# The second-layer sweep of the diagonal chunks: eight products a chunk replaced by batches of seven per quad that share the banks of the row block's batches

## The diff under test

For row blocks b = 1 to 6, the diagonal chunks' layer-2 uses (four of them, in row block b+1) become two batches of layer 2 alone: "late" (six products) and "late_sums" (eight), laid between the uses of row block b-1. They add to the same banks as layer 2's batches of row block b, which therefore stay open over the turn; layer 2's folds ("late_combine") come after them, and layer 1's alone after the batches. The next row block's first batch waits for layer 2's folds. Five filling uses follow the late combine, where one came before the four uses and four between them. Mixes for the first late batch are made right after the turn's vector work. Row block 0 and row block 7 keep plain uses on the diagonal. The fold order and its waits are also changed, and the slots of a pair of chunks are chosen by the partner's slot.

```diff
@@ -52,7 +52,7 @@
 T_BUFFERS = 3
 TURN_LAG = 2
 FIRST_FILL = 7
-SECOND_FILL = 1
+LATE_FILL = 5
 LAST_FILL = 5
 KEPT_BLOCKS = 3
 X_LOADS = 2
...
@@ -63,12 +63,14 @@
 BANKS = 8
 ONE, KEPT, AGAIN, TURN = 3, 4, 5, 6
 D_BANK, E_BANK = (7, 1), (0, 2)
+STREAMS = ("use", "direct", "sums", "late", "late_sums")
 P1, P2, P4 = (0, 2), (1, 3), ((2, 3), (0, 1))
 P3, P5, P6, P7 = (1, 3), (3, 1), (0, 2), (2, 0)
 def make_plan(blocks, per_block):
+
...
@@ -139,14 +141,20 @@
         fill = fill_of(b)
         if b:
             fill_with(take(fill, FIRST_FILL))
-            if b > 1:
-                for c in chunks(b - 1):
-                    step("use", 2, KEPT, b - 2, c)
+            if b == 1:
+                kept = [("use", 2, KEPT, 0, c) for c in chunks(0)]
+                first = [take(fill, 1) for _ in kept]
+                fill = [use for n, one in enumerate(first) for use in (kept[n], *one)] + fill
+            else:
+                own = [c // BATCH for c in chunks(b - 1)][::BATCH]
+                kept = [("use", 2, KEPT, b - 2, c) for c in chunks(b - 1)]
+                for n, lates in enumerate(([("late", b - 1, own[0])], [("late", b - 1, own[1])], [],
+                                           [("late_sums", b - 1, own[0])])):
+                    fill_with([*lates, kept[n]])
                 end(2, KEPT, b - 2, False)
-                fill_with(take(fill, SECOND_FILL))
-            kept = [("use", 2, KEPT, b - 1, c) for c in chunks(b - 1)]
-            first = [take(fill, 1) for _ in kept]
-            fill = [use for n, one in enumerate(first) for use in (kept[n], *one)] + fill
+                step("late_sums", b - 1, own[1])
+                steps.append(("late_combine", b - 1))
+                fill_with(take(fill, LATE_FILL))
         batches = b * per_block // BATCH
         left = sum(use[0] == "use" for use in fill) - (LAST_FILL if b == last else 0)
         for n in range(batches):
...
@@ -157,6 +165,8 @@
         if batches:
             step("sums", b, batches - 1)
             steps.append(("combine", b))
+            if b == last:
+                steps.append(("late_combine", b))
         fill_with(fill)
         for j in (b + 1, b):
             if j < blocks:
...
@@ -215,7 +225,8 @@
             if uses[key][0] == n:
                 free.sort()
-                near = [abs(s - loads[load][2]) < 16 for _, s in free for load in load_of[n][-1:]]
+                partner = current.get(name(step, (chunk[0], chunk[1] ^ 1)))
+                near = [abs(s - loads[partner][2]) < 16 for _, s in free if partner is not None]
                 after, s = free.pop(near.index(True) if near else 0)
                 assert after <= n
                 count[s] += 1
...
@@ -261,16 +272,17 @@
     assert 2 * D == P and n_chunks == CHUNKS * BLOCKS
     plan = make_plan(BLOCKS, CHUNKS // BLOCKS)
-    streams = [step for step in plan if step[0] in ("use", "direct", "sums")]
+    streams = [step for step in plan if step[0] in STREAMS]
     loads, load_of = place_loads(streams, CHUNKS // BLOCKS)
     parts = place_banks(plan)
     turns = [step[1:] for step in plan if step[0] == "turn"]
     ones_turned = [n + 1 for n, (layer, _, _) in enumerate(turns) if layer == 1]
-    batches = [step[1:] for step in streams if step[0] == "direct"]
-
-    direct_done = [n + 1 for n, step in enumerate(streams) if step[0] == "direct"]
-    batch_done = [n + 1 for n, step in enumerate(streams) if step[0] == "sums"]
+
+    batches = [step for step in streams if step[0] in ("direct", "late")]
+
+    direct_done = [n + 1 for n, step in enumerate(streams) if step[0] in ("direct", "late")]
+    batch_done = [n + 1 for n, step in enumerate(streams) if step[0] in ("sums", "late_sums")]
     with ExitStack() as ctx:
         def sb(name, shape):
...
@@ -450,45 +463,57 @@
                                          first and k == 0, last and k == CHUNK_TILES - 1)
                 return mm
-            def direct(i, n, slots_of, first, last):
+            def direct(i, slots_of, first, last):
                 for u, s in enumerate(slots_of):
-                    c = n * BATCH + u
+                    tile = (batches[i][2] * BATCH + u) * CHUNK_TILES
                     for layer in range(2):
                         for k, where in enumerate((P1, P2)):
-                            product(D_BANK[layer], where[layer],
-                                    yz[:, layer, c * CHUNK_TILES + k, 0:QUARTER],
+                            product(D_BANK[layer], where[layer], yz[:, layer, tile + k, 0:QUARTER],
                                     slots[:, s, k, 0:COLS], first and u == 0,
-                                    last and u == BATCH - 1)
+                                    last[layer] and u == BATCH - 1)
                 pe.wait_ge(features_mixed, 4 * i + 4)
                 for layer in (1, 0):
                     for u, s in enumerate(slots_of):
                         mm = product(D_BANK[layer], P4[layer][u], mix_of(i, 3)[:, layer, u],
-                                     slots[:, s, 1, COLS:2 * COLS], first, last)
+                                     slots[:, s, 1, COLS:2 * COLS], first, last[layer])
                 return mm
-            def sums(i, slots_of, first, last):
+            def late(i, slots_of, last):
+
+                pe.wait_ge(features_mixed, 4 * i + 4)
+                for u, s in enumerate(slots_of):
+                    product(D_BANK[1], P4[1][u], mix_of(i, 3)[:, 1, u],
+                            slots[:, s, 1, COLS:2 * COLS], False, last)
+                for u, s in enumerate(slots_of):
+                    tile = (batches[i][2] * BATCH + u) * CHUNK_TILES
+                    for k, where in enumerate((P1, P2)):
+                        mm = product(D_BANK[1], where[1], yz[:, 1, tile + k, 0:QUARTER],
+                                     slots[:, s, k, 0:COLS], False, last and u == BATCH - 1)
+                return mm
+
+            def sums(i, layers, slots_of, first, last):
                 pe.wait_ge(quads_summed, 4 * i + 2)
                 for u, s in enumerate(slots_of):
-                    for layer in range(2):
+                    for layer in layers:
                         product(E_BANK[layer], P5[layer], mix_of(i, 0)[:, layer, u],
                                 slots[:, s, 1, COLS:2 * COLS], first and u == 0,
-                                last and u == BATCH - 1)
+                                last[layer] and u == BATCH - 1)
                         product(E_BANK[layer], P7[layer], mix_of(i, 1)[:, layer, u],
                                 slots[:, s, 0, COLS:2 * COLS], first and u == 0,
-                                last and u == BATCH - 1)
+                                last[layer] and u == BATCH - 1)
                 pe.wait_ge(quads_summed, 4 * i + 4)
                 for u, s in enumerate(slots_of):
-                    tile = (batches[i][1] * BATCH + u) * CHUNK_TILES
-                    for layer in range(2):
+                    tile = (batches[i][2] * BATCH + u) * CHUNK_TILES
+                    for layer in layers:
                         product(E_BANK[layer], P6[layer], mix_of(i, 2)[:, layer, u],
                                 slots[:, s, 0, 0:COLS], first and u == 0,
-                                last and u == BATCH - 1)
+                                last[layer] and u == BATCH - 1)
                         mm = product(E_BANK[layer], P3[layer],
                                      yz[:, layer, tile + 1, QUARTER:2 * QUARTER],
                                      slots[:, s, 1, 0:COLS], first and u == 0,
-                                     last and u == BATCH - 1)
+                                     last[layer] and u == BATCH - 1)
                 return mm
             def turn(layer, b, n):
...
@@ -497,7 +522,7 @@
                 if n:
                     pe.wait_ge(rows_read, n)
                 if layer == 1 and b:
-                    pe.wait_ge(combined, b)
+                    pe.wait_ge(combined[0], b)
                 if layer == 2:
                     for q in range(HT):
                         mm = pe.transpose(turn_ps[:, 0, q * P:(q + 1) * P],
...
@@ -533,23 +558,32 @@
                     if emptied:
                         pe.wait_ge(agg_copied if emptied[0] == "end" else part_kept, emptied[1])
                     if first and bank in D_BANK + E_BANK:
-                        pe.wait_ge(combined, BLOCKS - 1)
+                        pe.wait_ge(combined[0], BLOCKS - 1)
+                        pe.wait_ge(combined[1], BLOCKS - 1)
                     mm = use(layer, bank, slots_of[0], c, first, last)
                 else:
-                    _, b, n = step
-                    first, last = n == 0, n == b * BT // CHUNK_TILES // BATCH - 1
-                    if step[0] == "direct":
+                    kind, b, n = step
+                    first, last = n == 0, n == (b + (kind in ("late", "late_sums"))
```

(103 more changed lines are left out.)

## The program it belongs to

```python
h = layernorm(x + (adj @ x) @ W0)
a = adj + I
dinv = where(a.sum(1) > 0, a.sum(1) ** -0.5, 0)
out = layernorm(h + ((dinv[:, None] * a * dinv[None, :]) @ h) @ W1)
```

## Where the time went without the edit

| | |
|---|---|
| time, median of 3 | 915.81 us (915.55 to 916.41) |
| profiled execution | 915.97 us, span 914.2 us |
| PE busy | 887.2 us (97%), 7996 matmul instructions |
| DVE busy | 516.8 us (57%), 877 instructions |
| ACT busy | 45.2 us (5%) |
| DMA share of the stretches 188 to 262, 262 to 348, 348 to 452, 452 to 563, 563 to 686 | 1.01, 0.96, 0.98, 0.94, 0.94 |
| DMA share of the stretches 686 to 800, 800 to 874, 874 to 904 | 1.00, 1.01, 0.93 |
| HBM read | 358.84 MB, 340 chunk loads |
| granted clock | 0.994 of full |

### Profiler output for the unedited kernel

The page is one execution under the profiler, slowest core; times in us unless marked ns, Lnnn a source line. Parts: engine busy times, 40 slices in busy tenths (PEclk is TensorE's granted clock), DMA queues, the critical chain, the costliest instruction groups (busy, mean ns, idle before and its releaser), DMA issues.

```text
span 914.2 us, 17548 instructions
## 1 busy us (share of the span) xinstructions
PE 887.2 (97%) x7996; PEld 281.4 (31%) x7996; DVE 516.8 (57%) x877; ACT 45.2 (5%) x103; POOL 0.2 (0%) x4
## 2 busy tenths in 40 slices
PE   7998799899999999999999999999999999999996
PEld 4332233223333333333323333233333233333331
DVE  2100331645457664775659857588855978763553
ACT  2100101000100010000100010000010000010111
POOL 0000000000000000000000000000000000000000
PEclk9999999999999999999999999999999999999999
DMA  9999999999999998999899997999979999999995
GB/s 382 421 420 422 420 419 420 422 420 420 420 391 423 421 399 331 421 420 422 359 415 405 386 406 267 421 410 391 389 284 390 420 409 387 399 421 419 420 423 207
DMA packets 50619, 362.09 MB, mean 396 GB/s; under 512 B 5616, under 2 KB 5744, under 8 KB 6768
## 3 DMA queue, kind: packets, MB, share of 16 engines
q1 hardware_dynamic: 49392, 358.86, 95.8%
q10 hardware_dynamic: 1152, 2.10, 0.6%
HBM read 358.84 MB, written 2.10 MB: 395 GB/s over the span
## 4 chain that ended last, share of the span: by engine, by line
PE 85%; DMA 13%; DVE 1%; issue 1%; ACT 0%; DVEq 0%
PE banks_ps L439 81%; DMA slots<-adj_chunks 13%; PE banks_ps L430 3%; PE banks_ps L509 1%; PE banks_ps L503 1%; DMA work<-params 0%; DVE work L782 0%; DVE work L774 0%; DVE g L797 0%; ACT agg_sb L610 0%; PE banks_ps L415 0%; PE banks_ps L409 0%; DVE work L668 0%; DVE work L672 0%; DVE sums L792 0%
## 5 line engine op out<-in xcount | busy, mean ns | idle before, releaser
L439 PE MATMUL banks_ps<-slots,yz 128*32 128x512 f32 x5952 | 707.9, 594 | 14.2 <-DMA slots<-adj_chunks 9.8
L439 PEld LDWEIGHTS banks_ps<-slots,yz 128*32 128x32 f32 x5952 | 205.4, 110 | 423.1 <-issue 391.2
L439 PE MATMUL banks_ps<-slots,mixes 128*32 128x512 f32 x1792 | 253.0, 594 | 0.0
L709 DVE TENSOR_TENSOR slots<-slots 128x1024 f32<-128x1024 f32 x56 | 68.5, 1224 | 106.9 <-PE banks_ps L439 106.7
L439 PEld LDWEIGHTS banks_ps<-slots,mixes 128*32 128x32 f32 x1792 | 71.3, 110 | 169.0 <-issue 163.6
L727 DVE TENSOR_TENSOR agg_sb<-agg_sb,banks_ps 32x512 f32<-32x512 f32 x56 | 38.4, 686 | 60.3 <-ACT held L601 58.8
L714 DVE TENSOR_TENSOR slots<-slots 128x1024 f32<-128x1024 f32 x56 | 68.6, 1226 | 1.9
L712 DVE TENSOR_TENSOR slots<-slots 128x1024 f32<-128x1024 f32 x56 | 68.6, 1226 | 1.9
L710 DVE TENSOR_TENSOR slots<-slots 128x1024 f32<-128x1024 f32 x56 | 68.2, 1219 | 0.0
L743 DVE TENSOR_TENSOR g<-banks_ps,g 128x512 f32<-128x512 f32 x8 | 5.5, 692 | 96.9 <-PE banks_ps L509 96.9
L727 DVE TENSOR_TENSOR held<-held,banks_ps 32x512 f32<-32x512 f32 x56 | 38.3, 684 | 1.8
(11 more groups left out here) (64 smaller groups left out, 168.1 us busy)
## 6 DMA issues: line engine op xcount, KB each, us to landing
slots<-adj_chunks SPq DMA_DIRECT2D x340, 1024.0 KB, 11.5
slots<-xT_parts SPq DMA_DIRECT2D x2, 1024.0 KB, 5.9
out<-g ACTq DMA_DIRECT2D x8, 256.0 KB, 7.2
work<-params SPq DMA_DIRECT2D x1, 224.0 KB, 2.5
```

Of the source, the lines that this page charges most:

```text
L439: return pe.matmul(banks_ps[quarter(q), bank, :], stationary, moving, start=first, stop=last)
L709: v.tensor_tensor(a22, a21, a22, ALU.add).then_inc(quads_summed, 1)
```

## A guess before measuring

TensorE, working without a gap from 188 to 875 us, was taken as the bound. Saving 5.2 us, less 1.0 for DMA, 1.0 for mixes and 0.7 for uneven quarters, gave -2.5 us: 913.3 us, between 910.3 and 917.0 us.

## On the chip

The edit cost 1.3% of the run time.

The changed kernel takes 927.86 us (927.62 to 928.05) against 915.81 us: ratio 1.0131, 95% interval 1.0118 to 1.0143. It is slower by 12 us; 913.3 us had been forecast.

What follows compares the result with a forecast made beforehand.

Steps and rivals of the forecast that it cites:

- Loads stay the same: Loads of the whole kernel: their number was to stay the same after the change.
- 24 products fewer save 5.2 us: Diagonal steps of row blocks 2 to 7: four products fewer, six times, at 0.216 us each, saving 5.2 us.
- the term for the quarters: Late batches: quarters 2 and 3 get uneven work, up to half of 0.86 us idle each time; 0.7 us allowed.
- The quads fit in the steps between: VectorE's quads, 4 x 1.22 us, were to fit in the steps between; nothing added.
- The late combine fits in five filling uses (8.6 us): Two copies and eight folds, 6.6 us, were to fit in five filling uses, barely where a turn comes first; nothing added.
- The mixes come 0.1 to 0.4 us late, some 1 us in all: After each turn, "late" waits for four halved mixes, ready about 572.1 us against 572.0 us for five uses; 1 us in all.
- 1.0 us of the saving is lost to the DMA at the two ends: Row blocks 2 and 7, beside the late-ending and the saturated DMA: 1.0 of their 1.7 us counted as lost.
- The other side: Slower case: uneven quarters eat the whole saving, waits for mixes and combine add 2 to 3 us, 918 us; chance 0.16.

## Afterwards

### Why the prediction was wrong

The forecast was 913.3 us, from 5.2 us of TensorE time saved less 2.7 us given back. The kernel took 927.86 us, 12 us more than before.

**Main cause.** TensorE had no gap in the stretch that sets the end, and the change puts one uneven load of the array's quarters (the four parts of 32 columns that work side by side) and up to four waits for VectorE into each of six row blocks. The uneven quarters cancel the saving, 4.7 of 5.2 us, and the waits for VectorE, some 12 us with the restarts behind them, are the loss. The row block from 569 us on takes 2.55 us more from turn to turn (125.41 against 122.86 us). In it and in all six, by runs:

| part | us in this block | us in all | from |
|---|---|---|---|
| four products fewer | -0.86 | -5.2 | 4 x 0.216 us, counted |
| uneven quarters | +0.76 | +4.7 | the quarters evened, in the kernel with the late quads and folds shortened: 124.05 to 123.29 |
| late quads | +0.61 | +3.7 | shortened to 8 of 512 columns: 125.41 to 124.80; in all six row blocks |
| late folds | +0.76 | +2.4 | six of eight shortened: 125.41 to 124.65; in the three row blocks with a layer-2 turn |
| first batch's quads | +0.79 | about +4.0 | the kernel before in the new order, plain products: 122.86 to 123.65; five row blocks |
| wait for the first mixes | about +0.5 | about +2.4 | read from the trace, not tried; five row blocks |
| sum | about +2.55 | about +12 | measured +2.55 and +12.05 |

The last part is an estimate: in the changed kernel "late" starts 10.57 us behind the start of the turn, 0.28 us later than the turn and five uses at the rate of before, and with the late quads and folds shortened and the quarters evened the 136 instructions from "late" to the layer-2 turn still take 0.19 us more than at the full rate. That the second part belongs to this wait is not shown.

In the prediction's own terms, the uneven quarters cost 4.7 us for the 0.7 allowed, the wait for the mixes some 2.4 for 1.0, the quads some 7.7 us and the late combine 2.4 us where nothing was allowed.

**"Loads stay the same": right.** 358.84 MB before and after. With the diagonal's plain uses moved in front of the batches and one use put between the first two batches, the kernel took 915.44 us, so this order of loads by itself costs nothing.

**"24 products fewer save 5.2 us", less 0.7 us for uneven quarters: the count was right, the term for the quarters was too small by 4 us.** The products were counted at their mean rate, a quarter of the array's time each. A product of 128 x 32 occupies one quarter for four times that, 0.86 us (where only two quarters work, the trace has two weight loads every 0.43 us, and a product is two instructions), and the time until the array drains is that of its fullest quarter. A pair of diagonal batches took 32 products before, eight in each quarter. Now it takes 28: quarters 0 and 1 have six, and quarters 2 and 3 still have eight (each late batch puts two there, each of its sums two). Nothing is saved where TensorE drains at a turn or a wait, as it does in every block. The row block from 188 us to its turn shows it bare: with the late quads and folds shortened nothing waits in it, it has 664 instructions in place of 672, and it takes 72.31 us as before. Evening the quarters brought it to 71.53 us, and the whole kernel from 921.96 to 917.24 us, 4.7 us, close to the 5.2 us. I had named this term and gave it 0.7 us; it was a simple count per quarter that was not made. The Trainium skill ("TensorEngine Tiling (Array Packing)", Key Properties) says that tiles operate independently and can run matmuls in parallel. The trace agrees. It also shows two quarters at work and two idle in the last 1.7 us before a layer-2 turn, while the profile calls the engine busy for all of the 1.70 us.

**"The quads fit in the steps between", put at nothing: wrong, some 7.7 us.** For the late batches I set 4.9 us of quads against the steps between, and they do nearly fit. But VectorE also makes the first full batch's mixes between the two sets of quads, and the second set ended 0.37 us after TensorE had run dry. With these quads shortened to 8 columns the kernel took 924.12 us, 3.7 us less. What I did not check at all is the row block's first ordinary batch. Before, the diagonal's uses and their fillers lay between the batches, and gave VectorE its 4.9 us. Moved in front of the batches, they leave 4.3 us of TensorE work there in five of the six row blocks. With that order alone, and plain products, the kernel took 920.84 us, 4.8 us more than the kernel before beside it (916.01 us), and some 4.0 us of loss of this kind are in the changed kernel too; this part has nothing to do with the seven-product sweep. One use between the first two batches took it away (915.44 us).

**"The late combine fits in five filling uses (8.6 us)", put at nothing: wrong in three row blocks.** In blocks with a layer-2 turn the copies start only after it, and the turn stands behind the first of the five uses. Four are left, 6.9 us, and copies and folds took 6.9 us from 596.72 us on (1.18 and 5.70 us), so that TensorE stood for 0.25 us. Shortening six of eight folds to 8 columns gave 0.76 us in each of these blocks, 2.4 us in all, and with the quads shortened as well 5.9 us.

**"The mixes come 0.1 to 0.4 us late, some 1 us in all": the lateness was right by the trace, the price too small.** "late" starts 0.28 us late in the row block read, with 0.2 us of idle time in five of the six. With the restart behind it that is about 0.5 us a block by the table's estimate, 2.4 us. It was not tried by itself.

**"1.0 us of the saving is lost to the DMA at the two ends": not borne out at the start, not tested at the end.** With the quarters evened, the row block behind the 188 us kept 0.78 of its 0.86 us. At the end the kernel before waits for its last loads; the changed kernel comes there 12.5 us later and no longer does, which gives 0.4 us back (87.4 us from the last turn to the end, against 87.9).

**The other side** had been named as uneven quarters that eat the saving plus 2 to 3 us of waits, 918 us, at a chance of 0.16. That uneven quarters eat the saving was right, but the quads of the late and of the first batches, 7.7 us, were missing from it, and the waits were taken too small: each one also costs an empty restart. TensorE's list has 7.7 us of idle time for VectorE, and the waits cost some 12 us.

### What to carry to other kernels

In a kernel whose bounding engine never waits, work moved out from between steps is worth what it hid: before moving it, list each chain on another engine that it covered, and compare that chain's length with what is left beside it. Where matrix products run in parts of the array, as here, count them for each part between two drains and take the fullest; a product taken from a part that is not the fullest saves nothing. And a chain that has "just enough" room, several times in a row on the same engine, should be priced as late, with the drain added to the wait.

### What the runs showed of the hardware

Quarters do not keep step. After the wait at 592.41 us the changed kernel's next four products all go to quarters 2 and 3: four instructions with mixes as stationary and four with plain features. A plain use over all quarters follows. The timeline starts four instructions every 0.43 us from the first moment, one of them with mixes and three plain:

```profile
592.41 0.62 PE L452 MATMUL banks_ps<-slots,mixes 128*32 128x512 f32 x1 [0.37 <-DVE slots L748]
592.42 0.65 PE L452 MATMUL banks_ps<-slots,yz 128*32 128x512 f32 x3
592.86 0.59 PE L452 MATMUL banks_ps<-slots,mixes 128*32 128x512 f32 x1
592.87 0.62 PE L452 MATMUL banks_ps<-slots,yz 128*32 128x512 f32 x3
593.29 0.59 PE L452 MATMUL banks_ps<-slots,mixes 128*32 128x512 f32 x1
593.30 0.63 PE L452 MATMUL banks_ps<-slots,yz 128*32 128x512 f32 x3
593.72 0.59 PE L452 MATMUL banks_ps<-slots,mixes 128*32 128x512 f32 x1
```

By 593.30 us nine plain instructions have started, and only four of them can belong to the four products; the other five or more are of the following use. The last of the instructions with mixes, which stands ahead of that use in the program, starts at 593.72 us. So instructions for quarters 0 and 1 began ahead of instructions that stand before them. The unevenness is not paid where it stands but at the next drain: the last 1.7 us before the layer-2 turn have two quarters at work, and the 24 instructions take 3.63 us, close to the four products of the fullest quarter (4 x 0.86 = 3.4 us). How far one quarter can run ahead of another was not measured.
